# Moving the first layer's shared expert out of the first stage's slots

## The chip, the cores and the metric

The kernel runs on one core of a Trainium2 chip. The metric is device time in microseconds (us) of one execution. Five engines work side by side, each through its own list of instructions in order, and meet only at semaphores: TensorE (PE, with its weight loads as PEld), VectorE (DVE), ScalarE (ACT), GpSimd (POOL) and SyncE (SP), which here only issues DMAs.

## The reference

Two layers run over x, 2048 tokens of 256 numbers, in float32. Each layer is an attention followed by a mixture of experts, both with a residual:

```
x = x + L0_xattn(layernorm(x), ctx)      # 8 heads, softmax(q k) v, output projection
x = x + L0_ffn(layernorm(x))             # 16 experts, top 2, plus a shared expert, all with biases
x = x + L1_xattn(layernorm(x), ctx, mask)  # one head, masked
x = x + L1_ffn(layernorm(x))             # 32 experts, top 6 by sigmoid, plus a shared expert
```

A shared expert runs for every token: `silu(h @ sw1 + sb1) * (h @ sw3 + sb3) @ sw2 + sb2`, with a hidden width of 352 in layer 0 and 192 (no biases) in layer 1. The routed experts run only for the tokens that chose them.

## The kernel before

Tokens are worked on in 16 tiles of 128 (`NT`). There are five stages with a barrier between them: `attend_heads` (layer 0's attention, router and shared expert), `experts` for layer 0, `attend_masked` (layer 1's attention, router and shared expert, after the results of layer 0 have been added), `experts` for layer 1, and `finish` (adds six result rows and the shared row of each token, and stores).

The two attention stages are software pipelines written out by hand. Each engine runs `step(i)` for slot i, and within a slot it does the parts of different tiles in a fixed order. In the first stage slot i holds: queries, keys and scores of tile i; softmax times values and the output projection of tile i-1; residual and norm of tile i-2; the router of tile i-3 and the shared expert's first matmuls (`shared_in`, L691) of tile i-3; the shared expert's rest (`shared_gates` L752, `silu` L901, `shared_hidden` L905, `shared_out` L670, `shared_add` L912) of tile i-4. On TensorE the order is written at L713: `turn_input`, `turn_probs`, `project_qk`, `project_v`, `logits`, `attend`, `shared_out`, `scores`, the router's ranks, `shared_in`, `turn_weights`, `output`. On ScalarE (L809) the slot starts with `keep_weightsT` and `shared_gates`, then come the copies of the transposes, q, k and v, the norm, the router's exponentials (`route_exps`) and the softmax's (`exps`).

The router of a tile ends in `router_dve_slots` (L485), which needs the ranks from TensorE (`router_pe_rank`, L475). GpSimd then sends the tile's rows to the experts' lists by indirect DMA (`router_pool_send`, L507), two sends per tile in the first stage and six in the masked stage. Between sends GpSimd also raises the norm's variance to -1/2 (`norm_rstd`, L362), for which VectorE waits in `norm_shift` (L372). In the masked stage (step functions at L1334, L1409, L1434, L1505) GpSimd's slot i is: three sends of tile i-3, `norm_rstd(i)`, three more sends. Its VectorE slot runs from the additions of layer 0's results (`add_first`) over the residual and the router to `norm_shift`, and ends with `router_dve_slots` of tile i-2. TensorE ends its slot with `shared_out(i-4)`, `shared_in(i-3)` of layer 1's own shared expert, and then the ranks of tile i-2.

After the last slot each attention stage turns the counts into the experts' tables (`router_pe_tables`, `router_dve_tables`). In `finish` SyncE loads six result rows per token into four buffers, GpSimd adds the shared rows kept in `m.z`, VectorE sums and ScalarE stores.

Of the kernel before, what the change touches and what calls it, by code (L numbers as in the profile page):

```python
# [23 lines left out]
P = 128  # L24
# [3 lines left out]
DC = D // P  # L28
# [104 lines left out]
def program(nc, a, out):  # L133
    ctx = ExitStack()
    with ctx:
# [29 lines left out]
        m.bias_in = m.z = None  # L165
# [25 lines left out]
        with nc.sbuf_tensor("shared_out", [P, NT, D], F32) as m.z:  # L191
            attend_masked(nc, m, a)
            m.phase.end()
            experts(nc, m, LAYERS[1])
            m.phase.end()
            finish(nc, m, out)
# [124 lines left out]
class Norms:  # L321

    def __init__(self, nc, ctx, m, name, h_lag):
        sb = lambda n, shape: ctx.enter_context(nc.sbuf_tensor(f"{name}_{n}", [P, 2] + shape, F32))
        sem = lambda n: m.phase.take(f"{name}_{n}")
        self.h_lag = h_lag
        self.stats, self.mv = sb("stats", [2, 6]), sb("mean_var", [2, 2])
        self.var, self.rstd, self.shift = sb("var_eps", [2]), sb("rstd", [2]), sb("shift", [2])
        self.queries = sb("queries", [D])
# [4 lines left out]
    def tile(self, i, side):  # L334

        return i + 1 if side == Q else i - self.h_lag
# [25 lines left out]
def norm_rstd(nc, pool, m, n, i):  # L362

    if not n.sides(i):
        return
    for side in n.sides(i):
        wait_reuse(pool, n.s_out[side], n.tile(i, side), 2)
    pool.wait_ge(n.s_var, i + 2)
    nc.gpsimd.tensor_tensor(n.rstd[:, i % 2, :], n.var[:, i % 2, :], m.mhalf[:, :], ALU.pow).then_inc(n.s_rstd, 1)  # L369


def norm_shift(nc, dve, n, i):  # L372

    if n.sides(i):
        dve.wait_ge(n.s_rstd, i + 2)
# [4 lines left out]
def norm_apply(nc, act, m, n, i, side, out):  # L380

    act.wait_ge(n.s_shift, i + 2)
# [7 lines left out]
class Router:  # L390

    def __init__(self, nc, ctx, m, l, hT_ps, logits_ps, rank_ps, count_ps, table_ps):
# [4 lines left out]
        self.l = l  # L397
        self.hT_ps, self.logits_ps, self.rank_ps, self.count_ps, self.table_ps = hT_ps, logits_ps, rank_ps, count_ps, table_ps
        self.hT = sb("hT", [DC, P])
# [21 lines left out]


# [13 lines left out]
def router_act_hT(nc, act, r, s_gu, t):  # L436

    act.wait_ge(r.s_hT_ps, t + 1)
    wait_reuse(act, s_gu, t, 2)
    nc.scalar.activation(r.hT[:, t % 2, :, :], r.hT_ps.rearrange("p (c n) -> p c n", c=DC), ACT.Copy).then_inc(r.s_hT_sb, 1)  # L440


def router_pe_logits(nc, m, r, t):

    for c in range(DC):
        last = nc.tensor.matmul(r.logits_ps, r.hT[:, t % 2, c, :], m.gate[r.l.n][:, c, :], start=(c == 0), stop=(c == DC - 1))
    last.then_inc(r.s_logits, 1)
# [76 lines left out]
def router_pe_tables(nc, pe, m, r):  # L524
# [3 lines left out]
    nc.tensor.matmul(r.count_ps, m.ones[:, :], r.cum[:, :], start=True, stop=True).then_inc(r.s_counts, 1)  # L528
    pe.wait_ge(r.s_tab, TABLE_STEPS)
# [5 lines left out]
def router_dve_tables(nc, dve, m, r):  # L535
# [3 lines left out]
    done = [0]  # L539

# [22 lines left out]
    dve.wait_ge(r.s_rows_ps, 1)  # L563
    parts = slice(TAB_PAD + l.full, TAB_PAD + l.full + e)
    v.tensor_copy(m.tab[:, 0, TAB_PAD:TAB_PAD + l.full], r.table_ps[:, 0:l.full])
    v.tensor_copy(m.tab[:, 1, TAB_PAD:TAB_PAD + l.full], r.table_ps[:, P:P + l.full])

    v.tensor_copy(m.tab[:, 0, parts], m.iota_e[l.n][0:1, :])
    v.scalar_tensor_tensor(m.tab[:, 1, parts], r.tf[0:1, :], float(P), m.list0[l.n][0:1, :], ALU.mult, ALU.add).then_inc(r.s_tables, 1)
    dve.wait_ge(r.s_tables, 1)  # L570


def tile_of(u, j, by, unroll=2):

    uu, jj = shifted(u, j, by, unroll)
    return uu * unroll + jj, jj, uu


def attend_heads(nc, m, a):
# [3 lines left out]
    with ctx:  # L583
# [9 lines left out]
        n = Norms(nc, ctx, m, "norm0", 2)  # L593
        r = Router(nc, ctx, m, l, h_ps[:, 0:D], h_ps[:, 256:256 + e], h_ps[:, 320:320 + e], h_ps[:, 352:352 + e], h_ps[0:1, 0:D])
        cwT_ps = h_ps[0:17, 384:512]
        gates, ups, out = m.pair[:, 0, :], m.pair[:, 1, :], m.pair[:, :, 3 * P:4 * P]
        tanh, biased, hidden = sb("shared_tanh", [P, 2, 3, P]), sb("shared_gates", [P, 2, 3, P]), sb("shared_hidden", [P, 2, 3, P])
# [3 lines left out]
        sm, pr, pT = sb("scores", [P, 2, 512]), sb("probs", [P, 2, 512]), sb("probsT", [P, 2, 512])  # L601
# [12 lines left out]
        s_gu, s_tanh, s_silu, s_hid, s_out, s_added = sem("gate_up_ps"), sem("tanh_done"), sem("silu_done"), sem("hidden_done"), sem("shared_out_ps"), sem("shared_added")  # L614
        s_cwT_ps, s_cwT = sem("weightsT_ps"), sem("weightsT_sb")
# [4 lines left out]
        with nc.Block() as block:  # L620

            @block.tensor
            def _(pe):
                mm = nc.tensor.matmul

                def turn_input(t):
                    pe.wait_ge(n.s_out[H], t + 1)
                    wait_reuse(pe, r.s_key, t, 1)
                    wait_reuse(pe, s_cwT, t, 1)
                    router_pe_transpose(nc, m, r, t)  # L630

                def turn_probs(t):
                    pe.wait_ge(s_exp, t + 1)
                    wait_reuse(pe, s_pT_sb, t, 1)
                    for g in range(4):
                        last = nc.tensor.transpose(pT_ps[:, g * P:(g + 1) * P], pr[:, t % 2, g * P:(g + 1) * P], m.ident[:, :])
                    last.then_inc(s_pT, 1)

                def project_qk(t):
# [5 lines left out]
                    for c in range(DC):  # L645
                        mm(q_ps[:, c * P:(c + 1) * P], n.queries[:, b, c * P:(c + 1) * P], m.wq, start=True, stop=True)
# [23 lines left out]
                def shared_out(t):  # L670
                    pe.wait_ge(s_hid, (t + 1) * 3)
                    pe.wait_ge(s_cwT, t + 1)
                    wait_reuse(pe, s_added, t, 1)
                    for half in range(2):
                        cols = slice(half * P, half * P + P)
                        for c, (f0, fs) in enumerate(l.shared):
                            rows = fs + 17 if c == 2 else fs
                            last = mm(out[:, half, :], hidden[0:rows, t % 2, c, :], m.sw_out[0][0:rows, c, cols], start=(c == 0), stop=(c == 2))
                    last.then_inc(s_out, 1)

# [10 lines left out]
                def shared_in(t):  # L691
                    wait_reuse(pe, s_hid, t, 1, 3)
                    wait_reuse(pe, s_added, t, 1)
                    for c, (f0, fs) in enumerate(l.shared):
                        for half, bank in ((0, gates), (1, ups)):
                            for d in range(DC):
# [942 lines left out]
```

## Time and profile before

| | us |
|---|---|
| median of 3 runs | 794.91 (788.53 to 797.46) |
| the profiled execution, its own time | 792.95 |
| its span | 791.1 |
| busy PE / DVE / POOL / ACT | 597.2 / 439.0 / 362.3 / 309.8 |
| mean granted TensorE clock | 0.878 |

The span is cut by the barriers roughly as follows: first attention stage to about 200 us, layer 0's experts to about 341, masked attention from 349 to about 512, layer 1's experts to about 741, `finish` from 746 to the end. Since the stages have different limits, the shares over the whole span say little; each stage is read by itself. In a row of instructions the columns are start (us), duration (us), engine, line, operation, output<-input, and in brackets the idle time ahead of it with what ended it. The granted clock is a share of the full 2.4 GHz; 0.50 is the lower level, 1.2 GHz.

### The profile page before, as it was taken

The page shows a single profiled execution, that of the slowest core. Times are in us where ns is not written, and L with a number is a line of the kernel's source. Part 1 is how long each engine was busy: PE and PEld are TensorE (multiplying, and loading weights), DVE is VectorE, ACT ScalarE, POOL GpSimd, SP SyncE. Part 2 cuts the span into 40 slices and gives each one's busy share as a digit, 9 for nine tenths or more (in the row PEclk, how much of TensorE's full clock was granted, in tenths as well). Part 3 has the DMA queues.
Part 4 walks back from the last instruction along what each step waited for, and adds up shares of the span by engine and source line. Part 5 has one row for each costly group of instructions (what it writes and reads, how often), then busy time and mean ns, then how long its engine had stood idle before and what let it go on. Part 6 is the DMA issues. An engine that isn't in the chain of part 4 may idle for free. (4 is left out here: it accounts for less than half of the span.)

```text
span 791.1 us, 16343 instructions
## 1 busy us (share of the span) xinstructions
PE 597.2 (75%) x3754; PEld 505.4 (64%) x3755; DVE 439.0 (55%) x1609; ACT 309.8 (39%) x948; POOL 362.3 (46%) x411
## 2 busy tenths in 40 slices
PE   1799999975599898917878766538779999999200
PEld 1588888865377676715766655437668888898100
DVE  3477777753244443436668665205446666666298
ACT  2677777732244343414344342113233333444000
POOL 4133444340033333422877787505446666666640
PEclk9899999996699999965789898659999999999655
DMA  6644444410475321025766673237766666343397
GB/s 149 185 113 119 121 129 116 173 39 23 101 191 139 94 68 25 29 84 146 259 211 218 226 244 121 105 88 219 210 191 180 184 184 188 88 122 87 109 355 305
DMA packets 104741, 117.44 MB, mean 148 GB/s; under 512 B 41501, under 2 KB 90460, under 8 KB 104546
## 3 DMA queue, kind: packets, MB, share of 16 engines
q1 hardware_dynamic: 87490, 76.95, 35.0%
q0 software_dynamic: 14592, 37.30, 13.1%
q10 hardware_dynamic: 2592, 2.41, 0.9%
q8 instruction: 28, 0.46, 0.3%
q14 instruction: 39, 0.32, 0.1%
HBM read 69.29 MB, written 53.58 MB: 155 GB/s over the span
## 5 line engine op out<-in xcount | busy, mean ns | idle before, releaser
L1217 POOL DMA_INDIRECT results<-moe_y,moe_place_and_weight x176 | 172.5, 980 | 213.4 <-ACT moe_y L1147 107.0
L1090 PE MATMUL bank<-w_in,moe_rowsT 128*128 x704 | 173.7, 369 | 0.0
L514 POOL DMA_INDIRECT lists<-route_rows,route_slots x128 | 126.5, 988 | 91.0 <-DVE route_slots L496 60.6
L1090 PEld LDWEIGHTS bank<-w_in,moe_rowsT 128*128 128x128 f32 x704 | 129.5, 194 | 20.3 <-issue 1.2
L1104 PE MATMUL banks<-w_out,moe_hiddenT 96*128 (+1 forms) x448 | 129.1, 388 | 6.0 <-DVE moe_hiddenT L1180 5.9
L1083 PE MATMUL bank<-ident,moe_rows 128*128 128x128 f32 x352 | 70.8, 284 | 40.1 <-DMA moe_rows<-lists 33.7
L1130 ACT ACTIVATE moe_rowsT<-bank 128x256 f32<-128x256 f32 x176 | 66.8, 380 | 58.8 <-PE bank L1083 58.2
L1083 PEld LDWEIGHTS bank<-ident,moe_rows 128*128 128x128 f32 x352 | 48.5, 144 | 63.0 <-DMA moe_rows<-lists 37.0
L1104 PEld LDWEIGHTS banks<-w_out,moe_hiddenT 96*128 96x128 f32 (+1 forms) x448 | 71.9, 192 | 12.2 <-issue 8.5
L1175 DVE TENSOR_TENSOR moe_hidden<-bank,moe_silu 128x96 f32<-128x96 f32 x128 | 33.0, 258 | 76.6 <-ACT moe_silu L1140 73.3
L1140 ACT ACTIVATE moe_silu<-bank 128x96 f32<-128x96 f32 x128 | 32.1, 251 | 106.4 <-PE bank L1090 106.4
L1180 DVE COPY moe_hiddenT<-bank 96x128 f32<-96x128 f32 (+1 forms) x176 | 55.5, 315 | 25.8 <-PE bank L1097 16.8
L1187 DVE TENSOR_SCALAR moe_y<-banks,moe_place_and_weight 128x256 f32<-128x256 f32 x128 | 61.9, 484 | 10.3 <-PE banks L1104 6.8
L1097 PE MATMUL bank<-ident,moe_hidden 128*96 128x128 f32 (+1 forms) x224 | 53.6, 274 | 0.5 <-DVE moe_hidden L1175 0.4
L1169 DVE TENSOR_TENSOR moe_gate_up<-bank,bias_in 128x352 f32<-128x352 f32 x48 | 25.1, 524 | 51.3 <-PE bank L1090 51.2
L369 POOL TENSOR_TENSOR norm_rstd<-norm_var_eps,mhalf 128x2 f32<-128x2 f32 x37 | 26.4, 715 | 51.1 <-DVE norm_var_eps L359 50.7
L697 PE MATMUL banks<-route_hT,sw_in 128*128 128x128 f32 (+1 forms) x384 | 48.4, 285 | 1.6 <-DVE x_all L915 1.6
L697 PEld LDWEIGHTS banks<-route_hT,sw_in 128*128 128x128 f32 (+1 forms) x384 | 45.4, 189 | 1.8 <-issue 1.8
L1140 ACT ACTIVATE moe_silu<-moe_gate_up 128x176 f32<-128x176 f32 x48 | 16.8, 349 | 72.1 <-DVE moe_gate_up L1169 70.7
L1331 PEld LDWEIGHTS banks<-route_hT,sw_in 128*96 128x96 f32 x256 | 38.2, 201 | 1.8
L1331 PE MATMUL banks<-route_hT,sw_in 128*96 128x128 f32 x256 | 39.2, 319 | 0.0
L1403 ACT ACTIVATE masked_shared_tanh<-banks 96x256 f32<-96x256 f32 x16 | 6.1, 380 | 77.9 <-PE banks L1331 77.9
(175 smaller groups left out, 1038.2 us busy)
## 6 DMA issues: line engine op xcount, KB each, us to landing
moe_rows<-lists SPq DMA_DIRECT2D x176, 128.0 KB
finish_results<-results SPq DMA_DIRECT2D x16, 768.0 KB
w_in<-in_wgu SPq DMA_DIRECT2D x16, 384.0 KB, 4.0
w_in<-in_w SPq DMA_DIRECT2D x16, 352.0 KB
lists<-zrow SPq DMA_DIRECT2D x32, 160.0 KB
masked_results<-results SPq DMA_DIRECT2D x16, 256.0 KB
w_out<-in_wd SPq DMA_DIRECT2D x16, 192.0 KB, 4.8
w_out<-in_w SPq DMA_DIRECT2D x16, 176.0 KB
```

Source lines behind the costliest of these rows:

```text
L514: pool.indirect_dma_start(m.lists[r.l.n][:, :], bass.IndirectOffsetOnAxis(ap=r.slot[:, t % 2, k:k + 1], axis=0), r.pay[:, t % ROWS, :], No ...
L697: last = mm(bank[0:fs, c * P:(c + 1) * P], m.sw_in[0][:, d, half * l.fs + f0:half * l.fs + f0 + fs], r.hT[:, t % 2, d, :], start=(d == 0), ...
L1083: last = nc.tensor.transpose(xT_ps[k % 2][:, c * P:(c + 1) * P], rows[:, k, c * P:(c + 1) * P], m.ident[:, :])
L1090: last = mm(gu_ps[k % 2][:, 0:2 * f], xT[:, k % 2, c, :], m.w_in[:, c, bass.ds(e * (2 * f), 2 * f)], start=(c == 0), stop=(c == DC - 1))
L1097: last = nc.tensor.transpose(hT_ps[k % 2][0:fc, c * P:(c + 1) * P], hid[:, k % 2, c * fc:(c + 1) * fc], m.ident[:, :])
L1104: last = mm(y_ps[k % 2][:, 0:D], hT[:, k % 2, c, :], w_out[:, c, bass.ds(e * D, D)], start=(c == 0), stop=(c == kc - 1))
L1130: nc.scalar.activation(xT[:, k % 2, :, :], xT_ps[k % 2][:, 0:D].rearrange("p (c n) -> p c n", c=DC), ACT.Copy).then_inc(s_xT, 1)
L1140: nc.scalar.activation(sil[:, k % 2, :], src, ACT.Silu).then_inc(s_sil, 1)
L1180: v.tensor_copy(hT[:, k % 2, :, :], hT_ps[k % 2][0:fc, 0:kc * P].rearrange("p (c n) -> p c n", c=kc)).then_inc(s_hT, 1)
L1187: v.tensor_scalar(y[:, k, :], y_ps[k % 2][:, 0:D], at[:, k, 1:2], None, ALU.mult).then_inc(s_y, 1)
L1217: pool.indirect_dma_start(m.res[l.n][:, :], bass.IndirectOffsetOnAxis(ap=at[:, k, 0:1].bitcast(U32), axis=0), y[:, k, :], None, bounds_che ...
L1331: last = mm(part[:, c, :], m.sw_in[1][:, d, first:first + fs], r.hT[:, t % 2, d, :], start=(d == 0), stop=(d == DC - 1))
```

## The change

The shared expert of layer 0 leaves the slots of the first stage. `m.turned` now keeps the transposed normed rows of all 16 tiles and `m.cw0` (copied by GpSimd) the router's weights of layer 0. Tiles 0 to 5 (`EARLY`) are done in the first stage's drain, two per slot from slot 16 on. Tiles 6 to 15 are done in the masked stage's slots -1 to 9, one per slot. The shared expert of layer 1 keeps the masked stage only for tiles 0 to 7 (`OWN`), from slot 10 on (`lag` is 10); tiles 8 to 15 are done in `finish`, with VectorE adding all shared rows and GpSimd nothing. Beside that: the first stage's query norm and its loads run one slot further ahead (`q_lead` 2), its softmax works in place, the tables' counts are taken one slot earlier, `shared_out` writes 256 columns at once rather than two times 128, and in `experts` the Silu writes over its input's buffer.

```diff
+EARLY, OWN = 6, 8
@@ first stage, TensorE step
-                    if added:
-                        shared_out(i - 4)
                     if now:
                         scores(i)
+                    if sh.exists(j - 2):
+                        first_pe_weights(nc, pe, m, sh, j - 2)
+                    if sh.exists(j):
+                        first_pe_in(nc, pe, m, sh, j)
                     if routed:
                         router_pe_rank(nc, pe, m, r, i - 3)
-                        shared_in(i - 3)
-                        turn_weights(i - 3)
                     if before:
                         output(i - 1)
+                    if sh.exists(j - 2):
+                        first_pe_out(nc, pe, m, sh, j - 2)
+                        first_pe_weights(nc, pe, m, sh, j - 1)
+                    if sh.exists(j + 1):
+                        first_pe_in(nc, pe, m, sh, j + 1)
+                    if sh.exists(j - 2):
+                        first_pe_out(nc, pe, m, sh, j - 1)
...
+                for i in range(NT + 3):
+                    step(i)
+                router_pe_count(nc, pe, m, r)
+                step(NT + 3)
                 router_pe_tables(nc, pe, m, r)
@@ first stage, GpSimd
+                def keep_weights(t):
+                    pool.wait_ge(r.s_weights, t + 1)
+                    g.tensor_copy(m.cw0[:, t, :], r.weights_row(t)).then_inc(s_kept, 1)
...
-                g.memset(tanh[:, :, :, :], 0.0)
-                g.memset(biased[:, :, :, :], 0.0).then_inc(s_init, 1)
-                each_slot(step, 1, 4)
+                each_slot(step, 2, 4)
@@ first stage, SyncE step
-                    t0, t = i + 2, i + 1
+                    t0, t = i + 3, i + 1
@@ new helpers, used by both attention stages
+def first_pe_in(nc, pe, m, sh, j):
+    l, t = LAYERS[0], sh.tile(j)
+    gates, ups = sh.banks[j % len(sh.banks)]
+    wait_reuse(pe, sh.s_hid, j, len(sh.banks), 3)
+    for c, (f0, fs) in enumerate(l.shared):
+        for half, bank in ((0, gates), (1, ups)):
+            for d in range(DC):
+                last = nc.tensor.matmul(bank[0:fs, c * P:(c + 1) * P], m.sw_in[0][:, d, half * l.fs + f0:half * l.fs + f0 + fs],
+                                        m.turned[:, t, d * P:(d + 1) * P], start=(d == 0), stop=(d == DC - 1))
+    last.then_inc(sh.s_gu, 1)
+def first_pe_out(nc, pe, m, sh, j):
+    pe.wait_ge(sh.s_hid, (j + 1) * 3)
+    pe.wait_ge(sh.s_cwT, j + 1)
...
+        last = nc.tensor.matmul(sh.out_ps, sh.hidden[0:rows, j % 2, c, :], m.sw_out[0][0:rows, c, :], start=(c == 0), stop=(c == 2))
...
+def first_act_gates(nc, act, m, sh, j):
+    gates, _ups = sh.banks[j % len(sh.banks)]
+    act.wait_ge(sh.s_gu, j + 1)
...
+def first_dve_hidden(nc, dve, m, sh, j):
+    v = nc.vector
+    _gates, ups = sh.banks[j % len(sh.banks)]
+    dve.wait_ge(sh.s_tanh, j + 1)
...
+def first_dve_add(nc, dve, m, sh, j):
+    t = sh.tile(j)
+    dve.wait_ge(sh.s_out, j + 1)
+    nc.vector.tensor_tensor(m.x[:, t, :], sh.out_ps, m.x[:, t, :], ALU.add).then_inc(sh.s_added, 1)
@@ masked stage, TensorE
                 def attend(t):
                     pe.wait_ge(s_pT_sb, t + 1)
                     wait_reuse(pe, s_x, t, 1)
+                    if sh.exists(t):
+                        pe.wait_ge(sh.s_added, t + 1)
...
                         logits(i - 2)
+                    if sh.exists(i):
+                        first_pe_weights(nc, pe, m, sh, i)
+                        wait_reuse(pe, s_x, i, 1)
+                        first_pe_out(nc, pe, m, sh, i)
                     if added:
-                        shared_out(i - 4)
+                        shared_out(i - lag - 1)
+                    if sh.exists(i + 1):
+                        first_pe_in(nc, pe, m, sh, i + 1)
                     if shared:
-                        shared_in(i - 3)
+                        shared_in(i - lag)
                     if routed:
                         router_pe_rank(nc, pe, m, r, i - 2)
@@ masked stage, ScalarE step
                     norm_input(i)
+                    if shared:
+                        shared_gates(i - lag)
+                    if sh.exists(i + 1):
+                        first_act_gates(nc, act, m, sh, i + 1)
@@ masked stage, VectorE step
                         drop_masked(t1)
+                    if sh.exists(t1):
+                        first_dve_add(nc, dve, m, sh, t1)
...
                     norm_shift(nc, dve, n, i)
+                    if sh.exists(i):
+                        first_dve_hidden(nc, dve, m, sh, i)
                     if routed:
                         router_dve_places(nc, dve, m, r, t2)
...
                         router_dve_slots(nc, dve, r, t2)
+                    if added:
+                        add_shared(t3 - 1)
...
+                v.memset(sh.tanh[:, :, :, :], 0.0)
+                v.memset(sh.biased[:, :, :, :], 0.0).then_inc(s_zeroed, 1)
@@ finish, VectorE
+                shared_hidden(0)
+                shared_hidden(1)
+
                 for t in range(NT):
...
                     v.tensor_tensor(xt, xt, part[:, b, D:2 * D], ALU.add).then_inc(s_d, 1)
+                    if t + 2 < len(late):
+                        shared_hidden(t + 2)
+                    if t < len(late):
+                        add_shared(t)
```

## Rows read from the trace of the kernel before

**Rows 1.** Busy time by stretch: length, busy us (and instructions) per engine, PEclk, DMA.
```profile
372.00:440.00 68.00, 53.63 (x315) 45.74 (x314) 47.27 (x230) 26.23 (x88) 50.97 (x54) 0.82 0.69 227
```

**Rows 2.** Instructions in order of time, one slot of the first stage.
```profile
103.18 0.37 ACT L757 ACTIVATE shared_tanh<-banks,sbias 128x128 f32<-128x128 f32 x1
...
103.55 0.60 PE L636 MATMUL bank<-ident,probs 128*128 128x128 f32 x4
...
104.86 0.56 DVE L903 SCALAR_TENSOR_TENSOR shared_tanh<-shared_tanh,shared_gates 128x384 f32<-128x384 f32 x1 [0.23 <-ACT shared_gates L758]
...
105.44 0.41 ACT L745 ACTIVATE qT<-bank 128x256 f32<-128x256 f32 x1
...
105.53 0.86 DVE L909 SCALAR_TENSOR_TENSOR shared_hidden<-banks,sbias,shared_tanh 128x128 f32<-128x128 f32 x3
...
109.29 2.71 PEld L697 LDWEIGHTS banks<-route_hT,sw_in 128*128 128x128 f32 x24
...
111.15 0.63 ACT L794 ACTIVATE probs<-scores 128x512 f32<-128x512 f32 x1 [1.85 <-DVE scores L880]
...
113.02 0.60 PE L636 MATMUL bank<-ident,probs 128*128 128x128 f32 x4
```

**Rows 3.** In order of time: slots 1 and 3, which hold no shared work yet.
```profile
22.03 1.12 PE L636 MATMUL bank<-ident,probs 128*128 128x128 f32 x4 [2.17 <-ACT probs L794]
...
24.89 0.38 ACT L745 ACTIVATE qT<-bank 128x256 f32<-128x256 f32 x1 [1.11 <-PE bank L647]
...
37.55 0.66 PE L636 MATMUL bank<-ident,probs 128*128 128x128 f32 x4 [1.03 <-ACT probs L794]
...
39.25 0.38 ACT L745 ACTIVATE qT<-bank 128x256 f32<-128x256 f32 x1 [0.37 <-PE bank L647]
```

**Rows 4.** In order of time: the first stage's start, and its drain's end.
```profile
7.91 0.42 SPq L999 DMA_DIRECT2D context<-in_ctx  x1
...
10.31 0.43 DVE L344 BATCH_NORM_STATS2 norm_stats<-x_all 128x6 f32<-128x256 f32 x1
...
184.11 4.71 PEld L697 LDWEIGHTS banks<-route_hT,sw_in 128*128 128x128 f32 x24 [0.61 <-issue]
...
199.85 0.15 DVE L569 SCALAR_TENSOR_TENSOR tab<-route_tiles,list 1x16 int32<-1x16 f32 x1
```

**Rows 5.** In order of time: one round of the masked stage's sends.
```profile
426.32 0.96 POOL L514 DMA_INDIRECT lists<-route_rows,route_slots  x1 [0.30 <-issue]
...
429.84 0.72 POOL L369 TENSOR_TENSOR norm_rstd<-norm_var_eps,mhalf 128x2 f32<-128x2 f32 x1
...
430.59 0.16 DVE L376 SCALAR_TENSOR_TENSOR norm_shift<-norm_mean_var,norm_rstd 128x2 f32<-128x2 f32 x1 [2.06 <-POOL norm_rstd L369]
...
433.75 0.73 PEld L1322 LDWEIGHTS banks<-sw_out,masked_shared_hidden 96*128 96x128 f32 x4
```

**Rows 6.** In order of time: the masked stage, the shifts of slots 0, 2 and 10.
```profile
358.87 0.15 DVE L376 SCALAR_TENSOR_TENSOR norm_shift<-norm_mean_var,norm_rstd 128x2 f32<-128x2 f32 x1
...
367.88 0.48 DVE L1477 SCALAR_TENSOR_TENSOR x_all<-bank,masked_recip,x_all 128x256 f32<-128x256 f32 x1 [2.03 <-PE bank L1304]
...
370.75 0.15 DVE L376 SCALAR_TENSOR_TENSOR norm_shift<-norm_mean_var,norm_rstd 128x2 f32<-128x2 f32 x1
...
372.24 0.20 DVE L496 MAX8 route_slots<-route_place_of_chosen 128x8 uint32<-128x32 f32 x1
...
373.30 1.04 POOL L514 DMA_INDIRECT lists<-route_rows,route_slots  x1 [3.13 <-DVE route_slots L496]
...
439.06 0.16 DVE L376 SCALAR_TENSOR_TENSOR norm_shift<-norm_mean_var,norm_rstd 128x2 f32<-128x2 f32 x1 [2.06 <-POOL norm_rstd L369]
```

**Rows 7.** In order of time: the last stage.
```profile
750.37 1.32 DVE L1589 TENSOR_TENSOR finish_sums<-finish_results 128x768 f32<-128x768 f32 x1 [13.51 <-DMA finish_results<-results]
...
784.61 0.95 DVE L1589 TENSOR_TENSOR finish_sums<-finish_results 128x768 f32<-128x768 f32 x1
...
786.73 0.95 DVE L1589 TENSOR_TENSOR finish_sums<-finish_results 128x768 f32<-128x768 f32 x1
```

More of the change, by code:

```diff
@@ L190, in program @@
             m.phase.end()
[L191 to L196, printed above, removed]
+        attend_masked(nc, m, a)
+        m.phase.end()
+        experts(nc, m, LAYERS[1])
+        m.phase.end()
+        finish(nc, m, out)
 def small_loads(m, a):
@@ L668, in attend @@
                     last.then_inc(s_o, 1)
[L670 to L679, printed above, removed]
                 def scores(t):
@@ L962, in step @@
                         neg_max(t3)
+                    norm_shift(nc, dve, n, i)
                     if before:
@@ L1330, in shared_in @@
                                 first = half * l.fs + c * fs
-                                last = mm(part[:, c, :], m.sw_in[1][:, d, first:first + fs], r.hT[:, t % 2, d, :], start=(d == 0), stop=(d == DC - 1))
+                                last = mm(part[:, c, :], m.sw_in[1][:, d, first:first + fs], r.hT(t, d), start=(d == 0), stop=(d == DC - 1))
                     last.then_inc(s_gu, 1)
                 def step(i):
-                    now, before, routed, shared, added = (exists(k, NT) for k in (i, i - 1, i - 2, i - 3, i - 4))
+                    now, before, routed, shared, added = exists(i, NT), exists(i - 1, NT), exists(i - 2, NT), exists(i - lag, OWN), exists(i - lag - 1, OWN)
                     if before:
@@ L1565, in finish @@
         part = ctx.enter_context(nc.sbuf_tensor("finish_sums", [P, 2, 3 * D], F32))
+        fs = l.shared[0][1]
+        sil, hidden = (ctx.enter_context(nc.sbuf_tensor(f"finish_{name}", [fs, 2, 2, P], F32)) for name in ("silu", "hidden"))
+        gates, ups = ([m.bank[b][0:fs, half * D:half * D + D].rearrange("p (c n) -> p c n", c=2) for b in range(2)] for half in range(2))
+        z_ps = [m.bank[2 + b][:, 0:D] for b in range(2)]
+        late = list(range(OWN, NT))
+        s_gu, s_sil, s_hid, s_z_ps, s_z = sem("gate_up_ps"), sem("silu_done"), sem("hidden_done"), sem("shared_out_ps"), sem("shared_added")
         s_res = [sem(f"results{i}") for i in range(BUFS)]
         s_a, s_b, s_c, s_d = sem("six_to_three"), sem("three_to_two"), sem("two_to_one"), sem("summed")
-        s_x, s_out = sem("shared_added"), sem("stored")
+        s_out = sem("stored")
         with nc.Block() as block:
```

324 lines of the change are left out of this document (191 added, 133 removed).

## The prediction

> **What bounds the kernel now.** I read the page's slices first (TensorE nearly always busy in the first stage, less so in the masked one), then busy time by stretch, then the instructions of single slots in order of time, since an engine that waits in one slot is bound by another one's order.
>
> First stage: a slot takes 9.47 us (103.55 to 113.02 [rows 2]). Follow one: TensorE turns the probabilities at 103.55; queries, keys and values go through ScalarE from 105.44; in one unbroken run of copies, norm, exponentials and VectorE's subtraction the softmax's exponentials start at 111.15 and end at 111.78. Only at 113.02 does TensorE turn them: for 1.24 us it is still at the shared expert's 24 weight loads (from 109.29) and what follows. So TensorE's order sets the slot, and taking the shared work out can save the 1.24 us and little more: the rest is a chain through ScalarE and VectorE.
>
> Masked stage: TensorE works 53.63 of 68 us there, at a granted clock of 0.82, GpSimd 50.97 [rows 1]. The round is GpSimd's: three sends from 426.32 to the norm's power at 429.84, which releases `norm_shift` at 430.59 after VectorE had waited 2.06 us for it [rows 5], then three sends more. Eight slots take 68.3 us (370.75 to 439.06 [rows 6]), 8.54 each. What matters: the ranks, and with them the next tile's slots, now depend on nothing behind `norm_shift`, so they are ready while GpSimd is still sending.
>
> Last stage: a tile's four sums take VectorE 2.12 us (784.61 to 786.73), and it is never idle after the first load at 750.37 [rows 7].
>
> **The change, part by part.** The sum is made against the profiled execution's 792.95 us; the median of the runs is 2 us above it.
>
> *First stage, slots 4 to 15.* The shared matmuls, six gate instructions and VectorE's five go. From the turn to the queries' copy a slot without shared work needs 1.70 us (37.55 to 39.25 [rows 3]), against 1.89 now (103.55 to 105.44); from there to the end of the exponentials 6.34 us stay (105.44 to 111.78 [rows 2]); the 1.24 us go. New slot 8.05 us, twelve of them: -17 us. What is late next is ScalarE: norm and router exponentials stand behind the copies of keys and values. VectorE's and GpSimd's own ring (sends, then `keep_weights`, one small copy I put at 0.3 us, then the power) stays just inside. The queries' norm one slot ahead, the softmax in place and GpSimd's copy change no wait that ends last: the buffers they reuse were freed two slots before.
> TensorE will now wait about 1 us in several places of each slot. In slot 3, which has such a wait (1.03 us) and no shared work, its transposes took 0.66 us, against 1.12 us in slot 1 at the lower level [rows 3]; I take the high clock.
> The Trainium skill's page "TensorE: Matmul & The Clock Gate", section "Loop structure matters more than you think", holds that long waits between bursts of matmuls, a DMA's in its example, let the clock drop. By it the first stage would lose its gain; that is rival B.
>
> *Start.* SyncE now loads the third tile of x ahead of the first context, and that load waits for the first tile's statistics. The context went out at 7.91; now it goes after 10.74 [rows 4], and the small loads and expert weights behind it in SyncE's queue move along. Slot 0 is covered by the table load and norm, slot 1 is not: +2.5, bounds 0 and +4. GpSimd loses two memsets, which nobody waits for.
>
> *Drain.* Six tiles in slots 16 to 18, two each, out of slot 19. Before, from slot 16's turn (113.02 plus five slots, 160.4) to the last table write (200.0 [rows 2, 4]) it took 39.6 us. After: slot 16 to the end of its second gate-up, about 9; then per slot two gate-ups of 2.7, two outputs of 1.15, VectorE's addition and hidden product between them, about 10; then the last pair and tables, about 9: 38 at the high clock. Before, the drain's last gate-up already ran low (4.71 against 2.71 us [rows 2, 4]). I take +1, bounds -3 and +4. Stage: -17 + 2.5 + 1 = **-14**, bounds -21 and -8 at the high clock.
>
> *Masked stage, slots 0 to 9.* Here the change adds a wait. TensorE's slot i holds `first_pe_out(i)`, which waits for `first_dve_hidden(i)`; VectorE does that only after `norm_shift(i)`, which waits for GpSimd. Behind it on TensorE are `first_pe_in(i+1)` and the ranks of tile i-2; VectorE's slots wait for the ranks, GpSimd's next sends for the slots, and the next `norm_shift` for three of these sends. That closes a ring:
> silu and hidden product 1.5 (104.86 to 106.39 [rows 2]) and 0.3 of starts; output, six matmuls of 256 columns, 1.1 (four take 0.73 [rows 5]) and 0.2 to start; gate-up 2.7 [rows 2]; ranks and slots 0.6; first send 1.06 later (372.24 to 373.30 [rows 6]); to the power 3.5 and to the shift 0.75 [rows 5]. Sum 11.7 us at the high clock, against 8.54. The other ring, over ScalarE's six gates (up to 2.2 us [rows 2]), attention, and residual to shift (2.87 us, 367.88 to 370.75 [rows 6]), comes out about equal.
> At the lower level output and gate-up grow by 4.71/2.71, some 2.8 us, and the attention's matmuls by 0.4 as the turn does [rows 3]: 14.9. The stage's granted clock of 0.82 [rows 1] means 36 in 100 of the time low; with that share a slot takes 12.8.
> Shifts 2 to 10: seven slots of 12.8 and one without gate-up of 9.3 make 99, against 68.3: +31. All high 91 (+23), all low 115 (+46). Slots 0 and 1, which send nothing, hang on the other ring alone: gates 2.2, the probabilities' copy and attention 0.9, residual to shift 2.3 (2.87 without the router's share), hidden product to gate-up 5.5: 10.9 high, 14.2 low, 12.1 taken: 24.2 against 11.9 (358.87 to 370.75 [rows 6]): +12, bounds +10 and +16. The memsets and gates ahead of slot 0 +3; the tables begin a slot earlier, so that their ten steps of some 0.2 us lie beside the last sends: -2. From slot 10 on layer 1's gates stand behind two norms on ScalarE, which puts the slots some 3.2 us after the shift, just what GpSimd's round covers (below, rival C); VectorE's extra addition lies in its idle time. I cost these slots at nothing; uncovered, they would cost a few tenths each. Stage: **+44**, bounds +34 and +63.
>
> *Last stage.* GpSimd's 16 additions go; they had slowed VectorE's first sums (1.32 against 0.95 us [rows 7]). VectorE gets eight hidden products and eight additions, some 0.37 us apart by the similar sums, and two products stand ahead of the first tile, behind a cold TensorE: start about 753 instead of 750.4, then 16 x 2.12 + 14 x 0.37 = 39, so 792 against 788.9: +3 to +5, **+4**, bounds 0 and +6.
> In `experts` the Silu in place changes no count and no wait: nothing.
>
> Sum: 792.95 - 14 + 44 + 4 = **827 us**.
>
> **The rivals.** A is this forecast; its own range is 806 (-21 + 34 + 0) to 854 (-8 + 63 + 6).
> B: TensorE's waits put it at the lower level in both stages. For: it has long waits in the masked ring; against: slot 3. The turn-to-copy step is then 2.86 us (22.03 to 24.89 [rows 3]), 1.2 more in each of twelve slots: first stage +1 instead of -14, masked +63, last +5: 862. This is the rule of the page named above, at the prices of these rows.
> C, the other side: the masked slot hides the work. For it: TensorE and VectorE do idle there. It holds if the slots are ready before GpSimd's second three sends end. A round of 8.54 after 426.32 the next first send starts, at 434.9, 4.3 us after the shift at 430.59 [rows 5]; less the 1.06 of a send's start, shift to slots may take 3.2 us. By my count it takes 6.4, which speaks against. If the steps overlap more than I see, the masked stage adds only its start, about +2, and 792.95 - 14 + 2 + 4 = 785, with the first stage's best 778.
> That the shared work does not leave the first stage's slots is excluded by the order of TensorE's list.
>
> **How the numbers follow.** Chances: A 0.77, B 0.08, C 0.15. Range 797 to 862: A, B and the ground between A's low edge and C; C itself is left out. A change of 1% (787 to 803 around the median) is about what a measurement of this kernel can tell from none. A's low edge and C's high edge give 0.10 within 1%; faster 0.13; slower 0.77.
>
> **What will show it.** In the trace of the changed kernel: first-stage shifts 8.0 us apart, TensorE turning the probabilities right as the exponentials end; masked shifts of slots 3 to 9 at 11.7 to 13.5 apart, GpSimd idle before its first send of each round until the slots come, TensorE's idle time ahead of the output matmuls ended by the hidden product; from slot 10 on 8.5 again; the last stage some 4 us longer. Wrong if masked slots stay near 8.5 (then C), or if the first stage's slots stay above 9 (then B, or a ring I did not see).

## The result, and the profile after

The change made the kernel slower. The changed kernel takes 845.21 us (median; 842.44 to 846.96), the kernel before, run again beside it, 796.18 us (788.53 to 802.38): a ratio of 1.062, 95% interval 1.058 to 1.067. The forecast was 827 us in a range of 797 to 862, so direction and range held. Of the terms, the first stage's lies outside its bounds (-21 to -8), and the masked stage's inside them (+34 to +63) but 9 us over. One of the eleven executions of the kernel before that stand beside the last experiments (805.65 us, at a lower granted clock) is left out of the ratio given there. The spans of the two profiled executions, 845.1 and 791.1 us, are 54 us apart. Cut by stage, each from SyncE's first transfer of that stage to that of the next (204.73 to 199.94 us for the first stage, and so on), they give:

| stage | before, us | after, us | difference | forecast |
|---|---|---|---|---|
| first attention | 204.7 | 199.9 | -4.8 | -14 |
| layer 0's experts | 144.4 | 144.3 | 0 | 0 |
| masked attention | 174.3 | 227.1 | +52.8 | +44 |
| layer 1's experts | 222.6 | 225.8 | +3.2 | 0 |
| last | 45.1 | 47.9 | +2.9 | +4 |

The masked stage first. In the page's costliest groups the sends wait longer (the first line is the kernel before, the others the changed one), and so does the added work (busy us, mean ns of one | idle time of the engine ahead of them, and what ended most of it):

```profile
L514 POOL DMA_INDIRECT lists<-route_rows,route_slots x128 | 126.5, 988 | 91.0 <-DVE route_slots L496 60.6
...
L523 POOL DMA_INDIRECT lists<-route_rows,route_slots x128 | 128.0, 1000 | 124.4 <-DVE route_slots L505 94.9
...
L636 PE MATMUL bank<-sw_out,sked_first_shared_hidden 128*128 128x256 f32 (+1 forms) x60 | 29.0, 656 | 35.8 <-DVE sked_first_shared_hidden L668 35.8
```

TensorE stood idle for 35.8 us ahead of layer 0's output matmuls, and all of it ended with the hidden product; GpSimd's sends stood 94.9 us behind VectorE's slots, 60.6 before. Of these waits 49.8 us lie in the first stage, about as before (51.5); in the masked stage they grew from 9.2 to 45.1 us. One round of the changed kernel's masked stage in order of time (start, duration, engine, line) shows the ring that links the two:

```profile
451.18 0.16 DVE L384 SCALAR_TENSOR_TENSOR norm_shift<-norm_mean_var,norm_rstd 128x2 f32<-128x2 f32 x1
...
451.92 0.86 DVE L668 SCALAR_TENSOR_TENSOR sked_first_shared_hidden<-banks,sbias,masked_first_shared_tanh 128x128 f32<-128x128 f32 x3
...
452.89 2.90 PE L636 MATMUL bank<-sw_out,sked_first_shared_hidden 128*128 128x256 f32 x6 [3.74 <-DVE sked_first_shared_hidden L668]
...
455.58 3.64 PE L618 MATMUL banks<-turned_rows,sw_in 128*128 128x128 f32 x24
...
459.11 0.18 PE L491 MATMUL bank<-route_chosen_before,ones 128*128 128x32 bf16 x1
...
459.55 0.20 DVE L505 MAX8 route_slots<-route_place_of_chosen 128x8 uint32<-128x32 f32 x1
...
460.55 0.96 POOL L523 DMA_INDIRECT lists<-route_rows,route_slots  x1 [5.30 <-DVE route_slots L505]
...
463.19 0.17 DVE L367 TENSOR_SCALAR norm_var_eps<-norm_mean_var 128x2 f32<-128x2 f32 x1
...
464.05 0.72 POOL L377 TENSOR_TENSOR norm_rstd<-norm_var_eps,mhalf 128x2 f32<-128x2 f32 x1
...
464.81 0.16 DVE L384 SCALAR_TENSOR_TENSOR norm_shift<-norm_mean_var,norm_rstd 128x2 f32<-128x2 f32 x1
```

Read it as a circle: shift at 451.18, hidden product to 452.78, output from 452.89, gate-up from 455.58, ranks, slots at 459.55, three sends from 460.55, power at 464.05, next shift at 464.81. That is 13.63 us, where the kernel before took 8.54 [rows 6]; the shift no longer ends GpSimd's round, it begins the wait of everything else. The statistics are ready at 463.36, 0.7 us ahead of the power: the other ring, through the attention, is almost as long.

The clock, first in the stretch of first-stage slots 4 to 15 of the kernel before, then in the same slots and in masked slots 0 to 9 of the changed kernel (length, busy us and instructions of TensorE, its weight loads, VectorE, ScalarE, GpSimd; granted clock; DMA share; GB/s):

```profile
49.63:163.19 113.56, 112.42 (x1028) 98.00 (x1025) 80.92 (x357) 87.24 (x273) 44.82 (x56) 1.00 0.42 127
...
52.34:156.37 104.03, 76.38 (x590) 59.80 (x586) 64.46 (x295) 67.00 (x186) 47.06 (x68) 0.89 0.42 137
355.40:488.66 133.26, 87.69 (x489) 75.92 (x489) 67.02 (x300) 45.30 (x152) 53.02 (x55) 0.75 0.39 123
```

The twelve first-stage slots, which had run at 1.00, run at 0.89. Two neighbours of them in the changed kernel:

```profile
82.76 0.63 ACT L866 ACTIVATE scores_then_probs<-scores_then_probs 128x512 f32<-128x512 f32 x1 [2.08 <-DVE scores_then_probs L960]
...
83.44 0.66 PE L738 MATMUL bank<-ident,scores_then_probs 128*128 128x128 f32 x4
...
84.83 0.60 PE L755 MATMUL bank<-context,w_attention 128*128 128x256 f32 x2
...
87.11 0.16 DVE L384 SCALAR_TENSOR_TENSOR norm_shift<-norm_mean_var,norm_rstd 128x2 f32<-128x2 f32 x1 [0.71 <-POOL norm_rstd L377]
...
91.15 0.41 PE L442 MATMUL bank<-ident,route_rows 128*128 128x128 f32 x2 [1.30 <-DVE route_place_of_chosen L498]
...
93.91 1.06 PE L755 MATMUL bank<-context,w_attention 128*128 128x256 f32 x2
...
96.15 0.15 DVE L384 SCALAR_TENSOR_TENSOR norm_shift<-norm_mean_var,norm_rstd 128x2 f32<-128x2 f32 x1
...
102.09 0.60 PE L755 MATMUL bank<-context,w_attention 128*128 128x256 f32 x2
...
104.38 0.16 DVE L384 SCALAR_TENSOR_TENSOR norm_shift<-norm_mean_var,norm_rstd 128x2 f32<-128x2 f32 x1 [0.72 <-POOL norm_rstd L377]
```

TensorE turns the probabilities as soon as the exponentials end (83.39, 83.44), as forecast; the 1.24 us of [rows 2] are gone. But the values' two matmuls take 0.60 us in one slot, 1.06 in the next, 0.60 in the one after, and the shifts stand 9.04 and 8.23 us apart in turn: TensorE falls to 1.2 GHz for a part of every other slot. The granted clock is 0.81 in the first of the two slots, with 0.50 from 93 to 95 us, and 1.00 in the second; over the twelve slots it alternates so, but for one pair of low slots. Ahead of this fall TensorE had done short bursts with waits between them, the longest of 1.30 us.

The last stage, where two hidden products now stand ahead of the first sum:

```profile
797.16 8.19 SPq L1681 DMA_DIRECT2D finish_results<-results  x5
...
801.35 0.42 DVE L1716 SCALAR_TENSOR_TENSOR finish_hidden<-finish_silu,bank 96x256 f32<-96x256 f32 x1 [13.39 <-ACT finish_silu L1748]
...
803.72 0.42 DVE L1716 SCALAR_TENSOR_TENSOR finish_hidden<-finish_silu,bank 96x256 f32<-96x256 f32 x1 [1.94 <-ACT finish_silu L1748]
...
804.05 0.95 DVE L1731 TENSOR_TENSOR finish_sums<-finish_results 128x768 f32<-128x768 f32 x1
```

The first sum begins 6.9 us after the stage's first load (4.3 before: 746.04 to 750.37 [rows 7]); the sums then last 38.9 us, as before (38.6).

### The profile page after: what moved, and what is told of

Read it like the earlier page. It is cut to its first block and busy times, and to the rows that moved or that the text cites. A ratio compares the mean times of both kernels' runs of the same rounds, so it can differ in the third digit from the quotient of the medians.

```text
span 845.1 us, 16045 instructions
## 1 busy us (share of the span) xinstructions
PE 623.3 (74%) x3658; PEld 521.9 (62%) x3659; DVE 444.3 (53%) x1621; ACT 309.1 (37%) x932; POOL 351.6 (42%) x410
## 5 line engine op out<-in xcount | busy, mean ns | idle before, releaser
L523 POOL DMA_INDIRECT lists<-route_rows,route_slots x128 | 128.0, 1000 | 124.4 <-DVE route_slots L505 94.9
L1162 PE MATMUL bank<-w_in,moe_rowsT 128*128 x704 | 175.8, 373 | 0.0
L1162 PEld LDWEIGHTS bank<-w_in,moe_rowsT 128*128 128x128 f32 x704 | 131.3, 197 | 20.6 <-issue 1.2
L1247 DVE TENSOR_TENSOR moe_hidden<-bank,moe_gate_up 128x96 f32<-128x96 f32 x128 | 33.0, 258 | 85.6 <-ACT moe_gate_up L1212 82.4
L1212 ACT ACTIVATE moe_gate_up<-bank 128x96 f32<-128x96 f32 x128 | 32.1, 251 | 109.0 <-PE bank L1162 108.2
L618 PEld LDWEIGHTS banks<-turned_rows,sw_in 128*128 128x128 f32 (+1 forms) x312 | 50.0, 241 | 13.8 <-DVE asked_first_shared_gates L1645 12.0
L618 PE MATMUL banks<-turned_rows,sw_in 128*128 128x128 f32 (+1 forms) x312 | 49.6, 332 | 11.6 <-DVE asked_first_shared_gates L1645 11.6
L636 PE MATMUL bank<-sw_out,sked_first_shared_hidden 128*128 128x256 f32 (+1 forms) x60 | 29.0, 656 | 35.8 <-DVE sked_first_shared_hidden L668 35.8
L636 PEld LDWEIGHTS bank<-sw_out,sked_first_shared_hidden 128*128 128x128 f32 (+1 forms) x60 | 18.5, 328 | 41.3 <-issue 35.4
L1212 ACT ACTIVATE moe_gate_up<-moe_gate_up 128x176 f32<-128x176 f32 x48 | 16.8, 349 | 73.1 <-DVE moe_gate_up L1241 70.4
L654 ACT ACTIVATE masked_first_shared_tanh<-banks,sbias 128x128 f32<-128x128 f32 (+1 forms) x30 | 11.0, 367 | 60.3 <-PE banks L618 60.3
```

Source lines behind the costliest of these rows:

```text
L523: pool.indirect_dma_start(m.lists[r.l.n][:, :], bass.IndirectOffsetOnAxis(ap=r.slot[:, t % 2, k:k + 1], axis=0), r.pay[:, t % ROWS, :], No ...
L618: last = nc.tensor.matmul(bank[0:fs, c * P:(c + 1) * P], m.sw_in[0][:, d, half * l.fs + f0:half * l.fs + f0 + fs], m.turned[:, t, d * P:(d ...
L636: last = nc.tensor.matmul(sh.out_ps, sh.hidden[0:rows, j % 2, c, :], m.sw_out[0][0:rows, c, :], start=(c == 0), stop=(c == 2))
L1162: last = mm(gu_ps[k % 2][:, 0:2 * f], xT[:, k % 2, c, :], m.w_in[:, c, bass.ds(e * (2 * f), 2 * f)], start=(c == 0), stop=(c == DC - 1))
L1212: nc.scalar.activation(sil[:, k % 2, :], src, ACT.Silu).then_inc(s_sil, 1)
```

## The experiments

The theory to test: in the masked stage the added wait of `first_pe_out` on the hidden product, which stands behind `norm_shift` on VectorE, closes the ring above; TensorE's lower clock makes it longer than the high-level sum of 11.7 us; in the first stage the clock alone takes back the rest of the gain. The rivals are named in each expectation. Where no interval is given, a run is one execution with its profile; the kernel before took 793.08 us beside the first four, 793.80 beside the next four, and 796.27 (median of eleven) beside the last two.

**Ranks ahead of the gate-up.**

```diff
+                    if routed:
+                        router_pe_rank(nc, pe, m, r, i - 2)
                     if sh.exists(i + 1):
                         first_pe_in(nc, pe, m, sh, i + 1)
                     if shared:
                         shared_in(i - lag)
-                    if routed:
-                        router_pe_rank(nc, pe, m, r, i - 2)
```

> Change against the kernel after: in the masked stage TensorE takes the ranks of tile i-2 between the output and the gate-up of layer 0, instead of behind the gate-up. Theory (two rings of nearly the same length tie: one over ranks, slots and three sends to the next norm_shift; the other over gate-up, ScalarE's gates, attention, residual and norm to the same norm_shift): the slots become ready some 3.3 us earlier in each round, but norm_shift only about 0.5 us earlier, so that masked shifts of slots 3 to 9 stand about 13.1 us apart instead of 13.63; whole kernel about 841 us. Rival (the ring over the sends alone sets the slot, as the sum in the prediction had it, and the other has slack): shifts about 10.3 us apart, whole kernel about 820 us.

854.73 us, and slots 5 to 8 take 13.6 us each, as without the edit. One round of this run:

```profile
453.92 2.90 PE L636 MATMUL bank<-sw_out,sked_first_shared_hidden 128*128 128x256 f32 x6 [3.70 <-DVE sked_first_shared_hidden L668]
...
457.16 0.20 DVE L505 MAX8 route_slots<-route_place_of_chosen 128x8 uint32<-128x32 f32 x1
...
458.16 0.95 POOL L523 DMA_INDIRECT lists<-route_rows,route_slots  x1 [2.71 <-DVE route_slots L505]
...
461.85 0.29 ACT L1447 ACTIVATE masked_probsT<-bank 128x128 f32<-128x128 f32 x1
...
464.61 0.72 POOL L377 TENSOR_TENSOR norm_rstd<-norm_var_eps,mhalf 128x2 f32<-128x2 f32 x1 [2.96 <-DVE norm_var_eps L367]
...
465.87 0.15 DVE L384 SCALAR_TENSOR_TENSOR norm_shift<-norm_mean_var,norm_rstd 128x2 f32<-128x2 f32 x1
```

The slots are ready 3.2 us after the output's start instead of 6.7, and GpSimd now waits 2.96 us for the statistics: the ring over the sends is cut, and the ring over gate-up, gates, attention and statistics sets the same 13.6. The rival falls. My 0.5 us of gain did not come either: the power is ready at 465.33, but VectorE first does the scores' maximum and the choice of experts, and the shift follows at 465.87. Of the 9.4 us that the masked stage grows by, 9.1 lie in slots 10 to 14 (9.7 to 10.8 us each, 8.3 in the changed kernel): there the edit puts the ranks ahead of layer 1's gate-up, and TensorE waits 2.0 to 3.0 us ahead of them for VectorE's choice (1.2 at most in the changed kernel).

**Hidden product early.**

```diff
                     if sh.exists(t1):
                         first_dve_add(nc, dve, m, sh, t1)
+                    if sh.exists(i):
+                        first_dve_hidden(nc, dve, m, sh, i)
                     if following:
...
                     norm_shift(nc, dve, n, i)
-                    if sh.exists(i):
-                        first_dve_hidden(nc, dve, m, sh, i)
```

> Change against the kernel after: VectorE does the layer 0 hidden product of slot i ahead of the slot's query statistics instead of behind norm_shift (its inputs, ScalarE's gates, are done in slot i-1). Theory (both rings pass through shift, hidden product, output; the added wait on norm_shift is what costs): output matmuls start right behind the logits, some 3.7 us earlier in the slot, masked shifts of slots 3 to 9 about 10.2 us apart instead of 13.63 (9.6 to 10.7), whole kernel about 812 us. Rival (TensorE's extra work at its lower clock level, or ScalarE's six gates, set the slot whatever the order): shifts stay over 12.5 us apart, whole kernel over 835 us.

803.13 us: 42 us back from one moved call. Slots 3 to 9 take 8.3 us, less than the 10.2 that I gave, because TensorE also gets its clock back. A round of this run, and the stretch of slots 4 to 9:

```profile
417.06 0.86 DVE L668 SCALAR_TENSOR_TENSOR sked_first_shared_hidden<-banks,sbias,masked_first_shared_tanh 128x128 f32<-128x128 f32 x3
...
418.70 1.56 PE L636 MATMUL bank<-sw_out,sked_first_shared_hidden 128*128 128x256 f32 x6 [0.45 <-DVE x_all L1562]
...
419.70 0.96 POOL L523 DMA_INDIRECT lists<-route_rows,route_slots  x1 [0.30 <-DVE norm_var_eps L367]
...
420.10 2.82 PE L618 MATMUL banks<-turned_rows,sw_in 128*128 128x128 f32 x24
...
420.67 0.73 POOL L377 TENSOR_TENSOR norm_rstd<-norm_var_eps,mhalf 128x2 f32<-128x2 f32 x1
...
396.31:446.34 50.03, 39.66 (x282) 34.74 (x281) 41.69 (x190) 26.38 (x92) 39.77 (x42) 0.95 0.72 237
```

The output waits 0.45 us for the residual instead of 3.74 for the hidden product, takes 1.56 us instead of 2.90, and GpSimd sends with no gap but its 0.30. The work is the same as in the changed kernel; its place on VectorE was the cost. Slots 0 to 2, which have no sends and a slower clock (0.86), still take 10 us each.

**Both edits.** 

> Both edits: hidden product early and ranks between output and gate-up. Theory: nothing of the routing waits for layer 0's work any more; the slot is then TensorE's own row (8.9 us busy in the kernel after) and one turn-to-attend round trip: masked shifts of slots 3 to 9 about 9.9 us apart, whole kernel about 810 us. Rival (GpSimd's round sets the slot as soon as the ring is cut, TensorE at the high level): 8.5 us apart, whole kernel about 797 us.

812.63 us, slots 3 to 8 of 9.5 to 10.3 us: near the number, but worse than the early product alone. One row points to the reason:

```profile
395.17 0.19 PE L489 MATMUL bank<-route_chosen,upper 128*128 128x32 bf16 x1 [0.91 <-DVE route_chosen L481]
```

Ahead of the gate-up the ranks make TensorE wait for VectorE's choice; gate-up, gates and the next copies follow late. That this wait of 0.91 us makes up the whole of the loss is not shown. In these two executions the order that the kernel had (ranks last) is the better one once the hidden product is early.

**Without layer 0's late work.** Edit: the late list of tiles is empty, `lag` stays 10; the kernel so leaves out layer 0's shared expert for tiles 6 to 15.

> Leaves out layer 0's shared expert for tiles 6 to 15 (nothing of it is done in the masked stage; layer 1's shared work stays in slots 10 to 17). Theory (the whole cost of the masked stage is that work in these slots): shifts of slots 3 to 9 about 8.3 us apart, GpSimd's round again, shift of slot 0 to shift of slot 10 about 78 us against 133.3, whole kernel about 790 us. Rival (a part comes from elsewhere in the changed stage, such as lists, loads or statistics): slots over 9 us apart, whole kernel over 800 us.

787.22 us; slots 3 to 9 take 8.3 us, and from the shift of slot 0 to that of slot 10 it is 76.8 us. The masked stage lasts 171.1 us: without that work nothing of the +52.8 is left, and the rival (a part from elsewhere in the stage) falls.

**Filler in the first stage.**

```diff
+                def fill(count):
+                    for k in range(count):
+                        mm(m.pair[:, 0, 0:P], m.ident[:, :], m.ident[:, :], start=True, stop=True)
...
+                    if 4 <= i < NT:
+                        fill(2)
                     if before:
                         output(i - 1)
+                    if 4 <= i < NT:
+                        fill(4)
```

> Change against the kernel after: in slots 4 to 15 of the first stage TensorE does six extra 128-column matmuls of no use in its idle time (two ahead of the attention's output, four behind it), written to a bank that nothing reads there. Theory (the slots alternate between about 8.25 and 9.05 us because TensorE's granted clock falls in every other one): no more fall, all twelve slots at 8.2 to 8.3 us, shift of slot 4 to shift of slot 16 about 99 us against 104.0, whole kernel about 840 us. Rival (the longer slots come from waits of other engines, and the filler only adds to TensorE's row): slots stay at 8.67 us on average or grow, whole kernel 845 us or more.

832.19 us. Slots 4 to 15 in this run:

```profile
52.02:148.79 96.77, 84.23 (x732) 68.72 (x729) 63.52 (x294) 65.87 (x183) 47.37 (x68) 1.00 0.45 147
```

The clock stays at 1.00 with 732 instructions where there were 590, and a slot takes 8.06 us on average, against the forecast's 8.05: the alternation was the clock. The parts agree too: from the turn to the queries' copy 1.59 us (1.70 forecast; 1.59 in the changed kernel's slots at the high clock, 2.2 to 2.9 in the others), from there to the end of the exponentials 6.34 to 6.72 (6.34 forecast). The first stage ends at 190.35 us, 9.6 us ahead of the changed kernel and 14.4 ahead of the one before; of the 13 us that this kernel gains, the rest lies mostly in layer 1's experts (221.3 against 225.8 us), which it doesn't touch.

**Filler in the masked stage, 24 and 15.** Edit: so many 128-column matmuls of no use between `first_pe_weights` and the wait of `first_pe_out`; nothing else is moved.

> Change against the kernel after: in masked slots 0 to 9 TensorE does 24 extra 128-column matmuls of no use between the logits and the layer 0 output matmuls, where it is idle for about 3.7 us; order and waits stay. Theory (the ring of waits is as the prediction has it, and it is longer than the sum at the high level because TensorE comes to output and gate-up at its lower clock after that idle time): output 1.56 us instead of 2.90 and gate-up 2.8 instead of 3.64, as in the run with the early hidden product; masked shifts of slots 3 to 9 about 11.4 us apart instead of 13.63, whole kernel about 824 us. Rival (the clock does not matter, some other wait sets the ring): shifts stay at 13.6 us or grow, whole kernel 845 us or more.

> As the masked run with 24 extra matmuls, but 15 of them: at the 0.115 us apart at which the 48 instructions of the 24 ran, 15 matmuls (30 instructions) end about 0.3 us before the hidden product is ready, where the 24 ended 1.5 us after it. Theory (the ring of waits plus the lower clock make the 13.63): with the clock kept up and nothing late, masked shifts of slots 3 to 9 about 11.4 us apart, whole kernel about 823 us. Rival (the gain of the 24 was the most there is, and the ring is longer than the sum even at the high level): 12.5 us or more, whole kernel 835 us or more.

With 24: 840.10 us and 12.9 us a slot, between theory and rival. Its rows say why:

```profile
446.26 5.53 PE L1428 MATMUL bank<-ident 128*128 128x128 f32 x48
...
449.20 0.86 DVE L668 SCALAR_TENSOR_TENSOR sked_first_shared_hidden<-banks,sbias,masked_first_shared_tanh 128x128 f32<-128x128 f32 x3
...
451.62 1.46 PE L636 MATMUL bank<-sw_out,sked_first_shared_hidden 128*128 128x256 f32 x6
```

The filler runs as 48 instructions, not 24, and lasts till 451.6, some 1.5 us after the hidden product. With 15:

```profile
446.75 3.51 PE L1428 MATMUL bank<-ident 128*128 128x128 f32 x30
...
449.69 0.86 DVE L668 SCALAR_TENSOR_TENSOR sked_first_shared_hidden<-banks,sbias,masked_first_shared_tanh 128x128 f32<-128x128 f32 x3
...
450.65 1.53 PE L636 MATMUL bank<-sw_out,sked_first_shared_hidden 128*128 128x256 f32 x6 [0.39 <-issue]
...
452.02 2.82 PE L618 MATMUL banks<-turned_rows,sw_in 128*128 128x128 f32 x24
...
402.99:460.44 57.45, 50.14 (x404) 46.36 (x404) 35.22 (x162) 23.32 (x83) 33.99 (x35) 1.00 0.52 171
```

825.28 us and 11.49 us a slot at a clock of 1.00, with every wait of the ring still in its place. So the ring itself is worth 11.5 us, and the lower clock the other 2.1 of the 13.63.

**Products behind the first sums of the last stage.** Edit, on top of the early hidden product: product j comes after the sums of tile j + 1, addition j after those of tile j + 3.

> The early hidden product as before, and in the last stage VectorE takes the two first layer 1 hidden products behind the sums of tile 1 and 2 instead of ahead of tile 0's. Theory (the last stage's extra time is its later start behind a cold TensorE): first sum about 4.3 us after the stage's first load instead of 6.9, last stage 45.5 us instead of 47.9, whole kernel 2.5 us under the run with the early hidden product alone, 800.5 us. Rival (the eight tiles' products and additions on VectorE are the cost): last stage stays at 47.5 us or more, whole kernel 803 us.

803.06 us; the last stage lasts 49.2 us, against 48.2 with the early product alone. Two rows:

```profile
757.80 0.96 DVE L1728 TENSOR_TENSOR finish_sums<-finish_results 128x768 f32<-128x768 f32 x1 [15.01 <-DMA finish_results<-results]
...
768.46 0.42 DVE L1716 SCALAR_TENSOR_TENSOR finish_hidden<-finish_silu,bank 96x256 f32<-96x256 f32 x1 [1.42 <-ACT finish_silu L1747]
```

The first sum now waits for its load and begins 5.8 us after the stage's first load, not 4.3; and VectorE waits later for a gate that TensorE does late at its lower clock. My edit was no better order, so it doesn't say how the 2.9 us divide between start and products.

**Two tiles in the drain, and all together.** Edit of the first, on top of the run before it: `EARLY, OWN = 2, 4`, with two waits that keep the additions to a row of x apart. The second adds the first stage's filler to it, leaves the last stage's order as it was, and has GpSimd do the two clears ahead of masked slot 0.

> As the run before it, and the tiles are divided anew: only 2 in the first stage's drain (instead of 6), 14 in masked slots -1 to 13, layer 1 keeps 4 tiles in the masked stage (instead of 8), 12 in the last stage. Theory (with the hidden product early the masked slots hide layer 0's work under GpSimd's round, a pair of tiles in the drain costs about 9 us): drain 18 us shorter, masked shifts still 8.3 us apart from slot 3 on, last stage 3 us longer, whole kernel about 785 us. Rival (the masked slots only hide it while few tiles are there, or VectorE's new order of additions lies on the path): masked slots over 9 us, whole kernel over 795 us.

> All that helped, together: filler matmuls in the first stage's slots, 2 tiles in the drain, 14 in the masked stage with the hidden product early, 4 and 12 tiles of layer 1; the two clears ahead of masked slot 0 go to GpSimd; the last stage as in the kernel after. Theory (terms add up, since each lies in another stage): first stage about 181 us to the experts' first load (190.4 with filler, less some 10 for four tiles), masked stage about 181.5, last stage about 50, whole kernel about 781 us, ratio to the kernel before 0.98. Rival (the drain's gain is lost again because layer 1's tiles pile up in the last stage and the filler's gain does not add): 790 us or more, no difference from the kernel before.

The first: 793.36 us. The first stage ends at 190.66 us against 200.72 with six tiles in the drain (197.55 in the run above), so four tiles there cost 7 to 10 us, not 18; masked slots stay at 8.2 to 8.5 us from slot 2 on but for one of 9.5, with 14 tiles in them; the last stage takes 50.4 us. The second, in five rounds: 785.12 us (782.45 to 786.66) against 796.27 (789.39 to 805.65), a ratio of 0.987, 95% interval 0.983 to 0.992. It is 1.3% faster than the kernel before, and not as fast as the theory's 781: masked stage 177.8 us, but first stage 183.7, layer 0's experts 148.0 (144.3 in the changed kernel, 147.0 in the run with the products behind the sums, with the same instructions in all three; not explained) and last stage 51.2.

## Why the prediction was right, and where it was off

- **Masked ring: shown.** The wait, what queues behind it, and the circle through ranks, slots and three sends are in the trace step by step; moving the hidden product alone opens the circle and gives 42 us back. That the second ring over the gates and the attention "comes out about equal" is shown by the run with the ranks first.
- **Its size: the clock's term was mis-sized.** Slots 3 to 8 take 13.5 to 14.0 us, not 12.8. By steps (shift to hidden product, start, output, gate-up, ranks to first send, sends, power to shift) the changed kernel has 1.60 + 0.11 + 2.69 + 3.37 + 1.60 + 3.50 + 0.76, the run with 15 filler matmuls 1.60 + 0.10 + 1.37 + 2.66 + 1.49 + 3.52 + 0.75 = 11.49; the forecast's high-level sum was 11.7. So the sum at the high level held, the output's step with it (1.37 against 1.1 and 0.2 to start). What the clock adds to a slot measured 2.1 us and was given 1.1. It was taken as a share of 36 in 100 of each matmul's time at the lower level, when TensorE comes to the output after 3.7 us of idling and does all of it low: 1.32 us of the 2.1 are the output's, where the share gives 0.3; the gate-up's 0.71 is what the share gives. The growth itself was also priced short, from weight loads (4.71/2.71, a factor of 1.7), when the output's matmuls go from 1.56 to 2.90 us. The forecast's slots 0 and 1 (24.2 us for two) took 27.0, short in the same way: slot 1 takes 13.93 us, and 11.40 with 15 filler matmuls, against a high-level sum of 10.9 (in slot 0 the filler ends some 3 us behind the hidden product, so that run doesn't tell). The tail (-1.6 against -2) held; the start cost 1.4 of the 3 given.
- **First stage: the clock was the failed step.** Twelve slots gained 9.5 us, not 17. The row that decided it, slot 3's transposes at 0.66 us [rows 3], was one slot; the many short waits that the change leaves drop the clock in every other slot. With filler the term comes out (8.06 us). Here what I had as rival B's mechanism happened by half: B priced every slot low. The rule in the Trainium skill's page "TensorE: Matmul & The Clock Gate", section "Loop structure matters more than you think", is that a long wait for a DMA between matmuls lets the clock drop. The trace agrees that waits drop it, with a clock of 0.89 in these slots against 1.00 before and 1.00 with filler, though the waits here are for other engines, and none is longer than 1.45 us. Start (+2.7 at slot 4's shift) and drain (+2.0) were near the +2.5 and +1 given.
- **Rival C** failed at its condition: shift to slots takes 8.4 us here, not the 3.2 it needed. But what it holds, that the slot can hide the work, is true as soon as the work doesn't wait for the shift.
- **Last stage**: +2.9 against +4; the later start is seen, its cause only in part.
- **Layer 1's experts**: +3.2 us that I costed at nothing. TensorE's granted clock there is 0.93 in the second 50 us against 1.00 before. In the ten runs above the same stage, with the same instructions, took 221.3 to 225.5 us, on both sides of the 222.6 of before; a spread from run to run is the likelier reading, but its cause isn't shown.
- **The sum.** The misses don't cancel: first stage 9.2 us, masked stage 8.8 and layer 1's experts 3.2 too low, the last stage 1.1 too high, 20 us in all between 827 and the profiled execution's 846.96. The range held because it was wide enough for them.

## What to carry to other kernels

On an engine that works in a fixed order, ask of every added step not only whether the engine has time, but which instruction stands ahead of it: work that is ready a slot earlier, put behind an instruction that waits for another engine, hands that wait to all its users. When work is taken off TensorE, price what is left at both clock levels, from rows with the same gaps; a slot with short waits spread through it is not like one with none. Price a matmul that stands behind a long wait at the lower level outright, from a matmul row at that level (here 2.90 us, where the high level takes 1.56), and not by the stage's mean clock.

## What the runs showed of the hardware

Matmuls of no use made the kernel faster: 142 more instructions recorded in twelve slots, and each slot 0.6 us shorter, by the clock alone (0.89 to 1.00). After 3.7 us without matmuls six 256-column matmuls ran wholly at the lower level (2.90 us, granted clock 0.50), and in 1.53 us where filler had kept TensorE busy up to 0.4 us before. A float32 128-column matmul of the filler shows as two instructions, 0.115 us apart.
